# Attention and a 4-bit feed-forward layer on one core: down-product operands replaced one inner pair at a time, weight sums made without a wait for stores, corner parts added on GpSimd first

### Which function is being tuned?

```python
def attn(x, Wqkv, bqkv, Wo, bo):                  # x: 1 x 2048 x 1024, head width 256
    q, k, v = split3(x @ Wqkv + bqkv)
    return softmax(q @ k.T / 16) @ v @ Wo + bo
def dequant(qweight, scales, qzeros, g_idx):      # 4 bits, 8 to a word
    return (w4 - z4[g_idx]) * scales[g_idx]
def ffn(x):                                       # inner width 2752
    h = silu(x @ Wg) * (x @ Wu)                   # Wg, Wu, Wd: dequantised
    return h @ Wd
x = layernorm(x + attn(x)); x = layernorm(x + ffn(x))     # all float32
```

### Which lines change?

Down weights: the units of a group of five columns are now 2, 1, 1, 1, 1, so that a column with two units always has both of one pair. GpSimd makes the first difference into a tile of its own, stores the second tile of the pair as it is, changes the first in place and stores it (`halves`); after the last block sum of the column it waits for the second tile's store, makes the other two sums and stores them (`sums`). The untouched first tile is no longer stored.

Down product: each operand has three slots, and one inner pair of it is loaded and split at a time, when the last token pair that needs the old one has passed. The pairs of token tiles no longer all take the same inner pairs at a time: `window(j)` says which. Depths are 2, 3, 3, 3 as before, so the matmuls are as many; the replacements are numbered 2 to 12, and two inner pairs are loaded a second time. Output corners: GpSimd adds the part that is known early (from P1, P6, P7), VectorE the last part from PSUM. The last rows are taken in another order, and the very last is normalised and stored in two halves.

```diff
-    def combine(self, pool, u):
+    def halves(self, pool, u):
         a, b = self.val[(u - 1) % 3], self.val[u % 3]
-        b11, b12, b21, b22 = a[:, 0:BANK], a[:, BANK:HID], b[:, 0:BANK], b[:, BANK:HID]
-        for v in (u - 1, u):
-            pool.wait_ge(self.stored[v % 3], self.store_count(v) - 16)
-        pool.tensor_tensor(out=b11, in0=b12, in1=b11, op=ALU.subtract).then_inc(self.combined, 1)
-        pool.tensor_tensor(out=b12, in0=b22, in1=b12, op=ALU.subtract).then_inc(self.combined, 1)
-        pool.tensor_tensor(out=b22, in0=b22, in1=b11, op=ALU.subtract).then_inc(self.combined, 1)
-        pool.tensor_tensor(out=b21, in0=b21, in1=b22, op=ALU.subtract).then_inc(self.sums_made, 1)
-        for v in (u - 1, u):
-            pool.dma_start(self.d["wt"][v - UNITS_IN], self.val[v % 3][:, :]).then_inc(self.stored[v % 3], 16)
+        i = (u - UNITS_IN) // 2
+        if i:
+            pool.wait_ge(self.diff_out, 16 * i)
+        pool.tensor_tensor(out=self.diff[:, :], in0=a[:, BANK:HID], in1=a[:, 0:BANK], op=ALU.subtract)...
+        pool.dma_start(self.d["wb"][i], b[:, :]).then_inc(self.stored[u % 3], 16)
+        pool.tensor_tensor(out=a[:, BANK:HID], in0=b[:, BANK:HID], in1=a[:, BANK:HID], op=ALU.subtract)...
+        pool.dma_start(self.d["wx"][i], self.diff[:, :]).then_inc(self.diff_out, 16)
+        pool.dma_start(self.d["wa"][i], a[:, :]).then_inc(self.stored[(u - 1) % 3], 16)
+
+    def sums(self, pool, u):
+        b, i = self.val[u % 3], (u - UNITS_IN) // 2
+        pool.wait_ge(self.stored[u % 3], self.store_count(u) - 16)
+        pool.tensor_tensor(out=b[:, BANK:HID], in0=b[:, BANK:HID], in1=self.diff[:, :], op=ALU.subtract)...
+        pool.tensor_tensor(out=b[:, 0:BANK], in0=b[:, 0:BANK], in1=b[:, BANK:HID], op=ALU.subtract)...
+        pool.dma_start(self.d["wc"][i], b[:, :]).then_inc(self.stored[u % 3], 16)
...
-SETS = (2, 3, 3, 3)
+DEEP, VISITS = 3, 4
...
+def window(j):
+    visit, tp = divmod(j, TOKEN_PAIRS)
+    first = DEEP * tp // TOKEN_PAIRS + (DEEP * visit - 1 if visit else 0)
+    return range(first, first + DEEP - (not visit))
...
-FIRST_SPLIT = {"B11": 292, "T2": 294, "T1": 296, "B21": 299, "T3": 300, "T4": 301, "B22": 302}
+FIRST_SPLIT = {"B11": 298, "T2": 299, "T1": 300, "B21": 301, "T3": 302, "T4": 303, "B22": 304}
+SPLIT_AFTER = {2: 1, 3: 3, 4: 6}
+SPLITS = sorted([(at, 0, name) for name, at in FIRST_SPLIT.items()] +
+                [(position(USED_BY[name], HALVES, SPLIT_AFTER[r] if r in SPLIT_AFTER else last_step(r - DEEP)) + 4, r, name)
+                 for r in range(2, RUNS) for name in USED_BY])
...
-        return range(UNITS_IN + (j - 1) * SLOTS // 18, UNITS_IN + j * SLOTS // 18) if 1 <= j <= 18 else range(0)
+        group, i = divmod(j - 1, 5)
+        first = UNITS_IN + 6 * group + (i + 1 if i else 0)
+        return range(first, min(first + (1 if i else 2), UNITS)) if 1 <= j <= 18 else range(0)
...
+            units = self.units(h, j - 2)
+            for u in units:
                 self.dq.finish(pool, u, u + 1)
-                    self.dq.combine(pool, u)
-            self.sums_last(pool, jj)
+            self.sums_last(pool, jj)
+            for u in units:
+                    self.dq.sums(pool, u)
...
             elif third and name == "P3":
-                dve.wait_ge(self.u2_done, full(jj))
-                dve.tensor_tensor(self.u2[s][:, :], self.u2[s][:, :], c, ALU.add).then_inc(self.c12_done, 1)
+                y = self.y[2 * of_pair(jj)[1]][:, BANK:HID]
+                dve.wait_ge(self.y_sum, 3 * j3 + 2)
+                dve.tensor_tensor(y, c, y, ALU.add).then_inc(self.c12_done, 1)
...
-        for t in range(NKEY - 3, NKEY):
-            statistics(t)
+            if third and j3 == PAIRS - 1:
+                if name in ("P5", "P2"):
+                    statistics(LAST_ROWS[name == "P2"])
+                elif name == "P4":
+                    statistics(LAST_ROWS[2])
+                    dve.bn_stats(self.stats[:, LAST_ROWS[3], 0, :], self.y[LAST_ROWS[3]][:, 0:BANK])
+        last_rows(LAST_ROWS[3])     # second half of the row: statistics, normalise; ScalarE has the first half
```

More of the change, by code:

```diff
@@ L204, in store_count @@
     @staticmethod
     def store_count(u):
-        return 16 * len([v for v in range(u % 3, u + 1, 3)]) + 16 * len([v for v in range(u % 3, u + 1, 3) if v >= UNITS_IN])
+        return 16 * sum(1 + (v >= UNITS_IN and v % 2) for v in range(u % 3, u + 1, 3))
     def is_stored(self, eng, u):
@@ L235, in finish @@
                 self.gather(pool, u + 2)
-            self.store(pool, u)
+            if u < UNITS_IN:
+                self.store(pool, u)
+            elif u % 2:
+                self.halves(pool, u)
 Projections = namedtuple("Projections", "sync gpsimd scalar vector tensor late_scalar late_vector late_tensor "
@@ L1067, in __init__ @@
         assert m.at <= keep["v_at"]
-        self.hf = [Map(nc, keep["k_at"] + 16384 + 8192 * s).put(f"c_hf{s}", [P, 2 * MOST, 2 * P], F32) for s in range(2)]
+        self.hf = [Map(nc, keep["k_at"] + 16384 + 8192 * s).put(f"c_hf{s}", [P, 2 * DEEP, 2 * P], F32) for s in range(2)]
         m = Map(nc, keep["v_at"])
@@ L1075, in __init__ @@
         self.tok["B11"] = m.put("c_B11", [P, 2, QUAD, BANK], F32R)
+        dq.diff = m.put("d_diff", [P, BANK], F32)
         assert m.at <= keep["slots"]
@@ L1086, in __init__ @@
               "B22": keep["v_at"] + 3 * 16384, "T3": keep["low"], "B11": keep["slots"], "T2": keep["slots"] + 12288}
-        self.td = {b: Map(nc, at[b]).put(f"e_{b}", [P, 2, MOST, BANK], F32R) for b in at}
+        self.td = {b: Map(nc, at[b]).put(f"e_{b}", [P, 2, DEEP, BANK], F32R) for b in at}
         places = [keep["v_at"] + 12288 + 16384 * i for i in range(4)]
@@ L1100, in __init__ @@
             sem(f"e_{n}") for n in ("var_done", "rstd_done", "normed", "stored"))
+        self.last_normed = [sem(f"e_last_normed{h}") for h in range(NH)]
         self.dve_step, self.pool_step = sem("e_dve_step"), sem("e_pool_step")
@@ L1129, in load_weights @@
         if jj >= FIRST_PAIR:
-            g, tp, pairs = of_pair(jj)
-            if g == 0 and tp % 2 == 0:
+            visit, tp = of_pair(jj)
+            if visit == 0 and tp % 2 == 0:
                 for p in range(2):
                     sp.wait_ge(self.h_out[tp // 2 % 2][p], 16 * SLOTS // 2 * (tp // 4 + 1))
-            first = 2 * sum(SETS[:g])
-            src = self.d["hs"][first:first + 2 * pairs].rearrange("n p t -> p n t")[:, :, 2 * P * tp:2 * P * (tp + 1)]
-            sp.dma_start(self.hf[s][:, 0:2 * pairs, :], src).then_inc(self.wf_in[s], 16)
+            at = 0
+            for pairs in parts(jj - FIRST_PAIR):
+                tiles = 2 * len(pairs)
+                src = self.d["hs"][2 * pairs.start:2 * pairs.start + tiles].rearrange("n p t -> p n t")
+                sp.dma_start(self.hf[s][:, at:at + tiles, :], src[:, :, 2 * P * tp:2 * P * (tp + 1)]
+                             ).then_inc(self.wf_in[s], 16)
+                at += tiles
         elif is_rest(jj):
@@ L1152, in load_tokens, with load_third @@
         sp.dma_start(self.xs[s][:, :, :], rows.rearrange("(t p) c -> p t c", p=P)).then_inc(self.xs_in[s], 16)
[L1154 to L1158, removed]
+    def load_third(self, sp, r, name):
+        if r >= DEEP:
+            sp.wait_ge(self.td_in[name], 16 * (r - 1))
+            sp.wait_ge(self.ready, position(USED_BY[name], HALVES, last_step(r - DEEP)) + 1)
+        elif r == 0 and name in FIRST_AFTER:
             after = FIRST_AFTER[name]
             sp.wait_ge(self.ready, position(after, HALVES - 1, TILES if after[0] == "R" else TILES - 1) + 1)
[L1161 to L1165, removed]
+        src, col = {"B11": ("wa", 0), "T3": ("wa", 1), "B21": ("wb", 0), "B22": ("wb", 1), "T1": ("wx", 0), "T4": ("wc", 0),
+                    "T2": ("wc", 1)}[name]
+        first, s, runs = r % INNER, r % DEEP, 1 if r else 2
+        sp.dma_start(self.td[name].bitcast(F32)[:, 1, s:s + runs, :],
+                     self.d[src][first:first + runs, :, bass.ts(col, BANK)].rearrange("i p c -> p i c")
+                     ).then_inc(self.td_in[name], 16)
     def load_sums(self, sp, tp):
@@ L1181, in y_loaded, with third_hi, third_lo, third_split @@
         eng.wait_ge(self.y_in[tp % 4], 32 * (tp // 4 + 1))
[L1185 to L1200, removed]
+    def third_hi(self, act, r, name):
+        t, s, runs = self.td[name], r % DEEP, 1 if r else 2
+        act.wait_ge(self.td_in[name], 16 * max(r, 1))
+        act.activation(t[:, 0, s:s + runs, :], t.bitcast(F32)[:, 1, s:s + runs, :], ACT.Copy).then_inc(self.td_hi_done, 1)
+    def third_lo(self, dve, r, name):
+        t, s, runs = self.td[name], r % DEEP, 1 if r else 2
+        dve.wait_ge(self.td_hi_done, splits_until(r, name))
+        dve.tensor_tensor(out=t[:, 1, s:s + runs, :], in0=t.bitcast(F32)[:, 1, s:s + runs, :],
+                          in1=t.bitcast(F32)[:, 0, s:s + runs, :], op=ALU.subtract).then_inc(self.td_lo_done, 1)
```

(130 more changed lines are left out.)

126 lines of the change are left out of this document (71 added, 55 removed).

### What did one profiled run look like?

One profiled execution on the slowest core, in us unless ns is written; L12 is line 12 of the kernel. 1 busy time (PEld: TensorE's weight loads), 2 busy tenths in 40 slices (PEclk: granted clock), 3 DMA queues, 4 the chain that ended last, 5 costly groups with the idle time before them and its releaser, 6 DMA issues.

```text
span 1802.8 us, 21891 instructions
## 1 busy us (share of the span) xinstructions
PE 1690.4 (94%) x7680; PEld 1388.2 (77%) x7680; DVE 1284.6 (71%) x1677; ACT 599.9 (33%) x990; POOL 942.7 (52%) x887
## 2 busy tenths in 40 slices
PE   8999899968999999999999998998989899999995
PEld 7888677756888888878888776877768688787774
DVE  7567777845878876644777676868768776877865
ACT  4223233323533333223433232322243423423433
POOL 5232534762456463451246666566637465655675
PEclk9999999998999999999999998998999999999998
DMA  6666463674445554443544545545364512414232
GB/s 217 216 211 230 137 224 126 245 278 152 162 134 193 192 173 157 158 153 135 187 134 167 183 173 177 206 157 199 146 210 171 202 54 88 140 53 167 84 123 94
DMA packets 109677, 297.93 MB, mean 165 GB/s; under 512 B 10517, under 2 KB 34289, under 8 KB 103168
## 3 DMA queue, kind: packets, MB, share of 16 engines
q1 hardware_dynamic: 82048, 194.93, 30.9%
q0 software_dynamic: 27088, 98.45, 16.5%
q10 hardware_dynamic: 432, 3.15, 0.5%
HBM read 198.37 MB, written 98.38 MB: 165 GB/s over the span
## 4 chain that ended last, share of the span: by engine, by line
PE 54%; POOL 13%; DVE 11%; DMA 11%; issue 8%; ACT 2%; SPq 0%; DVEq 0%; POOLq 0%; ACTq 0%
PE ps L90 18%; PE ps L91 17%; PE ps L92 17%; DMA wd<-d_val 4%; POOL e_y L1450 2%; DVE c_s L1235 2%; POOL c_sf L1246 1%; DMA d_sz<-table_up,idx_in 1%; POOL c_sf L1250 1%; PE ps L1283 1%; DVE d_val L158 1%; DVE b_stats L542 1%; DVE b_neg_max L786 1%; POOL c_sf L1269 1%; DVE d_q L144 1%
## 5 line engine op out<-in xcount | busy, mean ns | idle before, releaser
L1235 DVE TENSOR_TENSOR c_s<-c_sf,c_s 128x512 fp32r<-128x512 f32 (+2 forms) x296 | 228.4, 772 | 138.6 <-ACT c_s L1229 134.4
L1229 ACT ACTIVATE c_s<-c_sf 128x512 fp32r<-128x512 f32 (+2 forms) x296 | 169.0, 571 | 395.1 <-PE ps L92 304.8
L90 PE MATMUL ps<-c_T,c_s 128*128 128x512 f32 x680 | 271.7, 400 | 29.2 <-DVE c_s L1235 29.2
L91 PE MATMUL ps<-c_T,c_s 128*128 128x512 f32 x680 | 269.5, 396 | 0.0
L92 PE MATMUL ps<-c_T,c_s 128*128 128x512 f32 x680 | 268.9, 395 | 0.0
L90 PE MATMUL ps<-c_B,c_s 128*128 128x512 f32 x528 | 207.7, 393 | 0.2 <-DVE c_s L1235 0.2
L91 PE MATMUL ps<-c_B,c_s 128*128 128x512 f32 x528 | 206.4, 391 | 0.0
L92 PE MATMUL ps<-c_B,c_s 128*128 128x512 f32 x528 | 206.4, 391 | 0.0
L90 PEld LDWEIGHTS ps<-c_T,c_s 128*128 128x128 f32 x680 | 130.3, 192 | 60.1 <-DVE c_s L1235 32.6
L1235 DVE TENSOR_TENSOR c_s<-c_wf,c_s 128x512 fp32r<-128x512 f32 x130 | 127.7, 982 | 56.8 <-ACT c_s L1229 55.8
L1450 POOL TENSOR_TENSOR e_y<-e_y,c_u 128x512 f32<-128x512 f32 x64 | 90.6, 1416 | 127.8 <-DVE c_u L1613 118.3
(11 more groups left out here) (184 smaller groups left out, 3844.5 us busy)
## 6 DMA issues: line engine op xcount, KB each, us to landing
c_wf<-w_in SPq DMA_DIRECT2D x42, 1024.0 KB, 7.4
hs<-c_h SPq DMA_DIRECT2D x88, 256.0 KB, 2.9
w_in<-d_val POOLq DMA_DIRECT2D x48, 448.0 KB, 6.7
c_hf<-hs SPq DMA_DIRECT2D x24, 768.0 KB, 4.8
wd<-d_val POOLq DMA_DIRECT2D x22, 512.0 KB, 6.9
wt<-d_val POOLq DMA_DIRECT2D x22, 512.0 KB, 3.8
e_T<-wt SPq DMA_DIRECT2D x12, 768.0 KB, 6.0
a_x_f<-xT SPq DMA_DIRECT2D x32, 256.0 KB, 6.7
```

What stands on the lines that cost most here:

```text
L90: pe.matmul(out, lhs[0], rhs[0], start=first, stop=False, skip_group_check=chained)
L91: pe.matmul(out, lhs[0], rhs[1], start=False, stop=False, skip_group_check=chained)
L1229: act.activation(self.s_hl[b % 4][:, 0, 0:depth(jj), :], src, ACT.Copy).then_inc(self.shi_done, 1)
L1235: dve.tensor_tensor(self.s_hl[b % 4][:, 1, 0:k, :], src, self.s_hl[b % 4][:, 0, 0:k, :].bitcast(F32), ALU.subtract).then_inc(self.slo_done, 1)
```

### How fast was the old version?

| what | value |
|---|---|
| time, median of 3 (range) | 1801.3 us (1800.95 to 1804.62) |
| profiled execution: its own time, its span | 1804.67 us, 1802.8 us |
| TensorE matmul busy | 1690.4 us, 94% of the span, 7680 matmuls |
| VectorE, GpSimd, ScalarE busy | 1284.6, 942.7, 599.9 us |
| mean granted TensorE clock | 0.976 |

### What did the forecast say?

TensorE was taken to bound both stages wherever not starved, leaving starvation and the tail to win. Gains of 36 + 15 + 2 + 8 = 61 off 1801.3 give 1740, stated as 1741 us, range 1728 to 1762.

### Faster or slower?

The kernel now needs 0.85% less time.

| | median us | ratio to the kernel before, 95% interval |
|---|---|---|
| kernel before | 1801.6 (1800.95 to 1804.62) | |
| changed kernel | 1786.7 (1785.66 to 1788.32) | 0.9915 [0.9898, 0.9932] |

The change gains about 15 us, where 60 were forecast. The profiled execution has a span of 1783.9 us, 18.9 less than before. A visit is one pass of the eight pairs of token tiles.

What follows compares the result with a forecast made beforehand.

Steps and rivals of the forecast that it cites:

- Second half of gate and up: Second half of gate and up: with GpSimd's wait for a tile's store off the path, 36 of 41 us lost come back.
- Down stage: Down product: splits of one pair win back 15 of 20 us at set changes, plus 2 in the last visit.
- where GpSimd's corner additions leave the path: Last visit of the down stage: GpSimd's corner additions no longer on the path, 2 us back.
- spread that work: Down stage set changes: splits of one pair spread VectorE's work, 15 of 20 us back despite a shallow first visit.
- Tail: End of the kernel: with one half row left behind the last product, some 8 us go.
- The way to the other side: Down stage: 11 replacements each stall TensorE 6 us and lower its clock, 66 us, about 1807 us; chance of slower 0.03.

### Why was the prediction too optimistic by 46 us?

Forecast were 1741 us (1728 to 1762), measured 1786.7. The direction was right; the step that failed is the down stage: 17 us were to come back there, and it got 30.1 us longer.

*Second half of gate and up: 36 of 41 us come back.* Right in mechanism, and near in size: the part took 447.4 us before and 409.1 after, 38.3 less, and TensorE ran through it at 1230 matmuls in 280 us. The 41 us had been read off a stretch that began 111 us late and held 24 us of the down stage; counted by matmuls, 38.3 us were lost in this part and all came back, the granted clock rising from 0.95 to 1.00 with them. VectorE's waits there no longer include the one of 12.0 us for a store. The new handling of the down weights (the sums made without a wait for stores, the units of one pair in one column), put into the kernel before alone, took 1767.5 us, a ratio of 0.9814 [0.9786, 0.9842]. It was timed as a whole, so how much each of its two parts gives stays open.

*Down stage: 15 of 20 us at the set changes and 2 in the last visit come back, "where GpSimd's corner additions leave the path".* Wrong in sign. The stage got 30.1 us longer (the first of its four passes over the tokens +25.7, the middle two -3.8, the last +8.2; a pass is called a visit). There are two causes, shown one after the other.

The main one is the place of GpSimd's corner additions. The change didn't take them off the path, it put them on it: the additions of a step now come before the block sums of the step after, in one in-order queue. In the first visit such an addition waits for y rows (the rows that the output is added into, `e_y`) whose load is issued only one step ahead, behind a load that itself waits for this step's blocks; in the last visit it waits for a product of its own step, and the reciprocals of two rows follow before the block sums get their turn. With the additions moved behind the block sums, and nothing else, the kernel took 1760.8 us instead of 1786.7: the first visit fell from 111.4 to 94.5 us and the last from 132.7 to 124.7. With only the rows loaded a step earlier it took 1771.2 us and the first visit 94.7. Both edits together took 1758.1 us with the first visit at 94.6, so in the first visit the two edits open one and the same wait. With the order alone put right the down stage took 449.4 us, against 478.3 in the changed kernel and 448.2 before: the order accounts for 28.9 us. The new order can be read in the diff; the forecast weighed how busy VectorE is, and not what each addition on GpSimd waits for. The Trainium skill, page "PSUM — Partial Sum Buffer", section "Engine vs sequencer instructions", says that the GpSimd queue is strictly first in, first out. By that rule a block sum can't pass an addition that waits for its rows, and the trace agrees: in one step of the first visit GpSimd idles 4.24 us ahead of the first addition, then makes both additions and the block sums with no gap over 0.2 us.

The second is VectorE. The prediction said that splits of one pair "spread that work", and named only in passing that the shallow first visit leaves little room. It was too little. With both edits in (rows early, additions behind the block sums), VectorE was busy for 87.85 of 94 us in the first visit and 114.80 of 123 in the last. With the low parts of the 77 operands that are replaced one inner pair at a time made for 16 of 512 columns besides, a part of the result left out, the kernel took 1738.1 us: the first visit fell to 84.1 and the last to 115.0 us. A split was costed at 0.7 us; with both edits it took 0.93 to 0.95 us on average from the second visit on. Two of the eleven replacements also fall into the last visit, among its row statistics, because two inner pairs are loaded twice; before, that visit held only five of the seven wide splits (three pairs each) of the last set change, all in its first 20 us and ahead of any row statistics. With both edits, the two steps that hold most of these splits took 17.0 and 17.1 us against 14.4 for the steps at the visit's start; with the low parts thinned all eight took 14.4 or 14.5. The gain at the set changes that was forecast is there in small in the changed kernel: second and third visit together took 3.8 us less. With the order on GpSimd put right it was 7.8 us.

*Tail: 8 us go.* 6.5 us went (18.8 to 12.3 behind the last matmul): right in mechanism, 1.5 us short in size. From the start of VectorE's last corner to the start of the last activation 7.7 us went, but the work on that corner now starts 1.2 us after the last matmul's end, behind row statistics, where before it started at once.

*The way to the other side* in the prediction put a stall of TensorE at 6 us for each of the 11 replacements, 66 us in all, by VectorE's splits and a lower clock. It had the right engine for the second cause only, and priced it too high: the thinning gave 20.1 us in all (1758.1 to 1738.1), under 2 us a replacement. In the first visit the clock had no part in it: the granted clock was 0.97 before and after. Neither the forecast nor this rival had a term for the new order on GpSimd, 28.9 us, which is the main reason the range missed.

What stays open: the first step of the first visit takes 13.2 to 14.8 us in every kernel with the new operand handling and 13.5 in the one with the new weight sums alone, against 10.8 before; what holds it wasn't tried by itself.

### What carries over to other kernels?

When a diff makes an addition "early" on an in-order engine, write down for each instruction what it waits for and what stands behind it: an instruction whose input comes late must stand behind the ones that feed the bottleneck, not ahead of them, and its load must be issued before any load that waits for the bottleneck. A share of busy time that leaves 20% room (VectorE was busy for 67.04 of 85 us of the first visit before) isn't room for all the work that a change adds: with the waits on GpSimd taken out it came to 93% of a visit that was 9 us longer than before, in part because GpSimd lengthens some of VectorE's instructions. And a bundle should be timed in parts: in this case one part alone, the weight sums, was faster (0.9814) than the whole (0.9915).

### What did the runs show of the hardware?

VectorE's instructions with two operands in the core's memory (SBUF) get longer when they start while a GpSimd tensor operation is under way; those with an operand in PSUM didn't. One step of the last visit in the kernel with both edits, timeline view of VectorE and then of GpSimd:

```profile
1663.10 1.79 DVE L1248 TENSOR_TENSOR e_T<-e_T 128x512 fp32r<-128x512 f32 x1
1664.81 1.36 DVE L1289 TENSOR_TENSOR c_s<-c_sf,c_s 128x384 fp32r<-128x384 f32 x1
1666.09 0.68 DVE L1646 TENSOR_TENSOR e_y<-ps,e_y 128x512 f32<-128x512 f32 x1
...
1668.71 0.68 DVE L1248 TENSOR_TENSOR e_B<-e_B 128x512 fp32r<-128x512 f32 x1
```

```profile
1662.79 1.55 POOL L1523 TENSOR_TENSOR e_y<-e_y,c_u 128x512 f32<-128x512 f32 x1 [2.49 <-DVE c_u L1675]
1664.29 1.47 POOL L1323 TENSOR_TENSOR c_sf<-c_hf,c_sf 128x384 f32<-128x384 f32 x1
```

A split (L1248) of the same size takes 1.79 us when it starts during GpSimd's addition and 0.68 us when no GpSimd operation of that size is under way. From the second visit to the last (1405 to 1780 us), in the lines view of that kernel by shape (the last figures are busy us and mean ns):

```profile
L1248 DVE TENSOR_TENSOR e_T<-e_T 128x512 fp32r<-128x512 f32 x32 | 30.2, 945 | 12.5 <-ACT e_T L1243 12.5
L1646 DVE TENSOR_TENSOR e_y<-ps,e_y 128x512 f32<-128x512 f32 x24 | 16.3, 680 | 0.8 <-POOL e_y L1523 0.8
```

The Trainium skill, page "SBUF — State Buffer", section "SBUF: two separate sides", describes an exclusive lock on a port pair that the two engines share: whichever starts first holds it for its whole instruction, and of VectorE's operations those with two inputs there contend for it with a GpSimd operation that reads there. By that rule the split starts its work when GpSimd's addition ends, and the trace agrees: the addition ends at 1664.34, the split 0.55 us later at 1664.89. It is so throughout: of that kernel's 57 single splits from the second visit on, 33 took 0.67 to 0.70 us, and the other 24 all started during a GpSimd tensor operation and ended 0.55 us after it.
